# A token tower with attention: one accumulator bank, three score buffers, keys and queries moved by DMA

## The edit

- One accumulator bank for both head groups: a head's 25 columns of values hold 9 of its own and 16 zeros for the other group. Banks 0 to 5 are three score buffers, bank 6 the accumulator, bank 7 serves all other work.
- In a step both pairs of scores are issued, then the values of two steps before.
- For spans 1 to 3 the bf16 parts go to DRAM by DMA and come back as spread keys and queries; span 0 keeps the matmuls.
- Slice sums are made with the 66 row columns as weights and 512 slice columns moving, and stay in that orientation; the sums of span 2 are made inside the loop.
- The first norm of tokens 1024 to 2047 is moved into the loop and in part to GpSimd; all work between the steps has new places.

```diff
-        vals = sb("vals", [P, TILES, H, VW])
+        vals = sb("vals", [P, TILES, HG, VS])
...
-        LOGITS_AT, MAX_AT, EXP_AT = (14, 15, 17, 18), (15, 16, 18, 20), (17, 18, 20, 22)
-        SUM_AT, TURN_AT = (19, 21, 22, 24), (22, 24, 26, 28)
+        TURN_OUT, ATT_AT, PROJ_AT, NORM_AT, X2_AT = 2, 4, 5, 6, 9
+        LOGITS_AT, MAX_AT, EXP_AT = (10, 12, 14, 16), (11, 13, 15, 17), (12, 14, 16, 18)
+        SUM_AT, TURN_AT = (13, 15, 17, 19), (18, 19, 20, 21)
+        SUMS_AT = (23, 25, 27, 29)
         BY_HEAD = (TILES - 3, TILES - 1)
-        TOKENS_AT = [None, 5, 10, 15]
-        LIFTS = [(TOKENS_AT[c] + 2 + g, "k", c, g) for c in range(1, SPANS) for g in range(2)]
...
+        TOKENS_AT = [None, 2, 9, 14]
...
+            def parts_out(c, part):
+                sp.dma_start(parts_dram[c, part].rearrange("i d x t -> x (i d) t"), parts[:, c, part, :]
+                             ).then_inc(outs[part], 16)
+
+            def keys_in(c, slot, run):
+                sp.wait_ge(outs[run - 1], 16 * c)
+                for i in range(2):
+                    at = HALF * i + DH * slot
+                    sp.dma_start(Ks[at:at + DH * run, c, :, :].rearrange("p a t -> p (a t)"),
+                                 parts_dram[c, 0:run, i, :, 4:8].rearrange("a d x t -> a d (x t)")
+                                 ).then_inc(S[f"k_in{c}"], 16)
...
+                keys_in(c, 5, 1)
+                keys_in(c, 3, 2)
+                keys_in(c, 0, 3)
+                sp.wait_ge(S["q_set"], 1)
+                for part, slot, run in ((0, 0, 3), (1, 3, 2), (2, 5, 1)):
+                    queries_in(c, part, slot, run)
...
             def scores(n, pr):
...
-                if s >= 2:
-                    pe.wait_ge(S["exp_done"], s - 1)
+                if s == 2:
+                    pe.wait_ge(S["k_ok"], HEAD_PAIRS)
+                if s >= SCORE_BUFS:
+                    pe.wait_ge(S["exp_done"], s - SCORE_BUFS + 1)
...
-                    t = mm(bank(2 * pr + i), Ks[rows, J // 4, pair, J % 4 * P:(J % 4 + 1) * P], Qs[rows, c, pair, :],
-                           start=True, stop=True)
+                    t = mm(bank(2 * (s % SCORE_BUFS) + i), Ks[rows, J // 4, pair, J % 4 * P:(J % 4 + 1) * P],
+                           Qs[rows, c, pair, :], start=True, stop=True)
...
-                    t = mm(ps[32 * j:32 * j + VW, 6 + g, :], vals[:, J, HG * g + j, :], prob[:, s, j % 2, :],
-                           start=(n == first[grp]), stop=(n == last[grp]), skip_group_check=True)
+                    t = mm(ps[32 * j:32 * j + VM, PV_BANK, :], vals[:, J, j, VW * g:VW * g + VM], prob[:, s, j % 2, :],
+                           start=(n == SPAN_STEPS * c), stop=(n == SPAN_STEPS * c + SPAN_STEPS - 1),
+                           skip_group_check=True)
...
-                    for a in range(4):
-                        t = mm(bank(b)[:, a * P:a * P + V + 2], wn[:, s, a * P:(a + 1) * P],
-                               xa[:, 4 * c + s, 0:V + 2], start=(s == 0 and a == 0), stop=(s == 3 and a == 3),
-                               skip_group_check=True)
+                t = mm(bank(UNDER)[0:V + 2, :], xa[:, k, 0:V + 2], wn[:, s, :], start=(s == 0), stop=(s == 3))
...
                     if n < ATT_STEPS:
                         scores(n, 0)
+                        scores(n, 1)
                     if n >= LAG:
                         values(n - LAG)
-                    if n < ATT_STEPS:
-                        scores(n, 1)
                     under(n)
...
             c = SPANS - 1
-            slice_sums(c - 1, 5, [0])
-            att_turned(c, 0)
-            slice_sums(c - 1, 5, [1])
-            projection(c, 1)
-            slice_sums(c - 1, 5, [2, 3])
-            keep_clock(7, 10)
+            keep_clock(3, 4)
+            att_turned(c, 2)
+            projection(c, 3)
...
+            dve.wait_ge(S["norm_mm"], 1)
+            v.reciprocal(norm_r, bank(1)[0:V + 2, :]).then_inc(S["norm_ok"], 1)
```

More of the change, by code:

```diff
@@ L48 @@
 VW = DH + 1
+GROUP_ROW = 2 * DH
+VM = GROUP_ROW + VW
+VS = GROUP_ROW + 2 * VW
+SCORE_BUFS = 3
+PV_BANK, UNDER = 6, 7
 FAST_RANGE = 40.0
@@ L293, in _, with queries_in @@
             sp.dma_start(pk["corner"][:, :], packs["corner"]).then_inc(S["corner_in"], 16)
+            outs = [S["out0"], S["out1"], S["out2"]]
+            def parts_out(c, part):
[8 more added lines that the diff above has]
+                                 ).then_inc(S[f"k_in{c}"], 16)
+            def queries_in(c, part, slot, run):
+                for i in range(2):
+                    at = HALF * i + DH * slot
+                    sp.dma_start(Qs[at:at + DH * run, c, :, :].rearrange("p a t -> p (a t)"),
+                                 parts_dram[c, part, i, :, 0:4].rearrange("d x t -> d (x t)").unsqueeze(0)
+                                 .to_broadcast([run, DH, HEAD_PAIRS * SPAN])).then_inc(S[f"q_in{c}"], 16)
+            sp.wait_ge(S["k_set"], 1)
+            for c in range(1, SPANS):
+                sp.wait_ge(S["p0_ok"], c)
+                parts_out(c, 0)
+                sp.wait_ge(S["mid_ok"], c + 1)
+                parts_out(c, 1)
+                sp.wait_ge(S["parts_ok"], c + 1)
+                parts_out(c, 2)
+                keys_in(c, 5, 1)
[4 more added lines that the diff above has]
+                    queries_in(c, part, slot, run)
             sp.wait_ge(S["path_ok"], 1)
@@ L564, in scores @@
                 s = 2 * n + pr
-                pair = 2 * g + pr
-                if c == 0:
-                    pe.wait_ge(S["k_ok"], HEAD_PAIRS * (J // 4) + pair + 1)
+                pair = 2 * pr + g
+                if c == 0 and J < 4:
+                    pe.wait_ge(S["k_ok"], 2 * g + pr + 1)
+                elif c == 0 and J % 4 == 0:
+                    pe.wait_ge(S[f"k_in{J // 4}"], 16 * 6)
                 if n == 0:
@@ L582, in values @@
                 c, g, J = steps[n]
-                grp = 2 * c + g
                 if c == 0:
                     pe.wait_ge(S["v_ok"], J // 4 + 1)
[L586 to L589, removed]
+                if n == 0:
+                    pe.wait_ge(S["q_ok"], 2)
+                elif n == SPAN_STEPS * c:
+                    pe.wait_ge(S["osb_ok"], c)
                 pe.wait_ge(S["exp_done"], 2 * n + 2)
@@ L666, in under @@
                     if n == TOKENS_AT[c]:
-                        rows_turned(c)
+                        rows_turned(c, UNDER)
                     if n == TOKENS_AT[c] + 1:
[L669 to L672, removed]
+                        queries_keys(c, UNDER)
+                    if n == TOKENS_AT[c] + 2:
+                        value_rows(c, UNDER)
                 c, at = n // SPAN_STEPS - 1, n % SPAN_STEPS
                 if 0 <= c < SPANS - 1:
[L676 to L681, removed]
+                    if at == TURN_OUT:
+                        turn(c)
+                    if at == ATT_AT:
+                        att_turned(c, UNDER)
+                    if at == PROJ_AT:
+                        projection(c, UNDER)
+                    if at == X2_AT:
+                        x2_turned(c, UNDER)
                     for s in range(4):
@@ L684, in under @@
                         if at == LOGITS_AT[s]:
-                            slice_logits(k, 5 - s % 2, k - 1 if s >= 2 else 0)
+                            slice_logits(k, UNDER, k if s >= 1 else 0)
                         if at == TURN_AT[s]:
[L687 to L692, removed]
@@ L694, in general @@
-            def general(c):
[L696 to L704, removed]
-                                       start=True, stop=True)
-                            t.then_inc(S["row_scores"], 1)
-                            pe.wait_ge(S["row_prob"], u + 1)
-                            for J in range(TILES):
-                                t = tr(bank(4 + J // 4)[:, J % 4 * P:(J % 4 + 1) * P], row_s[:, J * P:(J + 1) * P],
-                                       ident)
-                            t.then_inc(S["row_T"], 1)
-                            pe.wait_ge(S["rowT_ok"], u + 1)
-                            for J in range(TILES):
-                                t = mm(bank(0)[:, 0:VW], rowT[:, J * P:(J + 1) * P],
-                                       vals[:, J, bass.ds(2 * pair + i, 1), :], start=(J == 0), stop=(J == TILES - 1))
-                            t.then_inc(S["row_pv"], 1)
@@ new lines, in under @@
+                            weights_turned(k, UNDER, k if s >= 1 else 0)
+                        if at == SUMS_AT[s]:
+                            slice_sums(k)
+            def general(c):
+                for g in range(2):
+                    with pe.Fori(0, 2) as pr:
+                        with pe.Fori(0, 4) as q:
+                            pe.wait_ge(S["row_fixed"], 16 * c + 8 * g + 4 * pr + q + 1)
+                            for i in range(2):
+                                rows = slice(HALF * i, HALF * i + HALF)
```

(165 more changed lines are left out.)

388 lines of the change are left out of this document (179 added, 209 removed).

## The computation

```python
qkv = (x @ qkv_w + qkv_b).reshape(Bw, Nw, 3, nh, dh)
q, k, v = (qkv[:, :, 0], qkv[:, :, 1], qkv[:, :, 2])
attn = jnp.einsum('bnhd,bmhd->bhnm', q * scale, k)
...
attn = jax.nn.softmax(attn + bias[None], axis=-1)
out = jnp.einsum('bhnm,bmhd->bnhd', attn, v).reshape(Bw, Nw, Cd)
return out @ proj_w + proj_b
...
slice_weights = jax.nn.softmax((x_mid @ W_slice + b_slice) / temp, axis=-1)
slice_norm = slice_weights.sum(axis=2)
slice_token = jnp.einsum('bhnc,bhng->bhgc', fx_mid, slice_weights)
slice_token = slice_token / (slice_norm[..., None] + 1e-05)
```

## Where the time went without the edit

| | before |
|---|---|
| median of 3 runs | 423.38 us (423.14 to 425.75) |
| profiled execution, its own time | 425.0 us |
| its span in the trace | 423.2 us |
| TensorE matmuls busy | 379.3 us (90%) |
| ScalarE busy | 289.8 us (68%) |
| VectorE busy | 176.5 us (42%) |
| chain that ended last | PE 62%, ACT 15%, DVE 11%, issue 10% |
| first and last score matmul start | 82.1 us, 365.3 us |

### One profiled run, no edit

The page is one execution under the profiler, slowest core; times in us unless marked ns, Lnnn a source line. Parts: engine busy times, 40 slices in busy tenths (PEclk is TensorE's granted clock), DMA queues, the critical chain, the costliest instruction groups (busy, mean ns, idle before and its releaser), DMA issues.

```text
span 423.2 us, 6620 instructions
## 1 busy us (share of the span) xinstructions
PE 379.3 (90%) x2578; PEld 163.5 (39%) x2578; DVE 176.5 (42%) x555; ACT 289.8 (68%) x362; POOL 27.2 (6%) x30
## 2 busy tenths in 40 slices
PE   6789898798988999999899999999999989779885
PEld 6566787512222112222124222222422222177862
DVE  4556648795255122253610153531132352125641
ACT  1135545475676999998996998999699999601411
POOL 1500012000000000000200000020000020000200
PEclk9999999979799999999999999999999999958999
DMA  8400000000000000000000000000000000000002
GB/s 272 101 2 0 2 1 2 0 0 2 2 0 0 2 2 2 0 2 0 2 1 2 2 0 2 0 2 1 2 2 0 2 0 2 2 4 0 2 2 50
DMA packets 3459, 4.94 MB, mean 12 GB/s; under 512 B 2272, under 2 KB 2528, under 8 KB 3424
## 3 DMA queue, kind: packets, MB, share of 16 engines
q1 hardware_dynamic: 3424, 4.47, 3.7%
HBM read 3.95 MB, written 0.52 MB: 11 GB/s over the span
## 4 chain that ended last, share of the span: by engine, by line
PE 62%; ACT 15%; DVE 11%; issue 10%; DMA 1%; POOL 0%; ACTq 0%; DVEq 0%
PE ps L595 19%; ACT prob L1387 13%; PE ps L576 13%; PE ps L657 4%; PE ps L359 4%; PE ps L638 3%; PE ps L529 3%; PE ps L433 2%; PE ps L818 2%; PE ps L622 1%; PE ps L603 1%; PE ps L516 1%; PE ps L646 1%; ACT wn L1377 1%; DVE wT L943 1%
## 5 line engine op out<-in xcount | busy, mean ns | idle before, releaser
L1387 ACT ACTIVATE prob<-ps 128x1024 f32<-128x1024 f32 x256 | 244.9, 1026 | 34.8 <-PE ps L576 34.1
L595 PE MATMUL ps<-prob,vals 128*9 128x512 f32 x1024 | 137.1, 608 | 0.1
L576 PE MATMUL ps<-Qs,Ks 64*128 64x512 bf16 x512 | 96.6, 393 | 15.6 <-ACT prob L1387 11.9
L576 PEld LDWEIGHTS ps<-Qs,Ks 64*128 64x128 bf16 x512 | 24.9, 93 | 160.5 <-ACT prob L1387 95.1
L343 POOL TENSOR_TENSOR wn<-wn,s 128x512 f32<-128x512 f32 x15 | 15.5, 1042 | 314.9 <-DVE s L1115 314.8
L359 PE MATMUL ps<-pack_early 128*128 128x128 f32 x222 | 31.4, 299 | 4.4 <-DMA pack_early<-in_early 4.2
L359 PEld LDWEIGHTS ps<-pack_early 128*128 128x128 f32 x222 | 30.1, 214 | 5.5 <-DMA pack_early<-in_early 4.2
L595 PEld LDWEIGHTS ps<-prob,vals 128*9 128x9 f32 x1024 | 15.2, 88 | 31.8 <-issue 28.9
L1377 ACT ACTIVATE wn<-wn 128x512 f32<-128x512 f32 x14 | 8.9, 635 | 23.0 <-DVE wn L1107 23.0
L1125 DVE COPY wT<-ps 128x512 f32<-128x512 f32 x12 | 8.3, 692 | 33.1 <-PE ps L646 33.1
L657 PE MATMUL ps<-xa,wn 128*128 128x66 f32 x128 | 18.9, 313 | 3.4 <-issue 3.1
(11 more groups left out here) (227 smaller groups left out, 333.7 us busy)
## 6 DMA issues: line engine op xcount, KB each, us to landing
pack_msg<-in_msg SPq DMA_DIRECT2D x1, 682.0 KB, 7.0
pack_ffn<-in_ffn SPq DMA_DIRECT2D x1, 612.0 KB, 7.1
pack_corner<-in_corner SPq DMA_DIRECT2D x1, 516.0 KB, 9.6
xT<-in_ids SPq DMA_DIRECT2D x2, 256.0 KB, 4.4
out<-prob SPq DMA_DIRECT2D x2, 256.0 KB, 3.0
pack_early<-in_early SPq DMA_DIRECT2D x1, 393.5 KB, 3.4
pack_mlp<-in_mlp SPq DMA_DIRECT2D x1, 384.0 KB, 5.9
folds<-in_fx SPq DMA_DIRECT2D x1, 256.0 KB, 9.5
```

The lines of the kernel that those rows point to most:

```text
L576: t = mm(bank(2 * pr + i), Ks[rows, J // 4, pair, J % 4 * P:(J % 4 + 1) * P], Qs[rows, c, pair, :], start=True, stop=True)
L595: t = mm(ps[32 * j:32 * j + VW, 6 + g, :], vals[:, J, HG * g + j, :], prob[:, s, j % 2, :], start=(n == first[grp]), stop=(n == last[grp]) ...
L1387: a(prob[:, s % PROBS, :, :], ps[:, 2 * pr:2 * pr + 2, :], ACT.Exp).then_inc(S["exp_done"], 1)
```

## Timing with the edit

Change in run time: -0.71%.

| | before | after |
|---|---|---|
| median | 423.35 us (422.37 to 426.50, 8 runs) | 420.68 us (419.05 to 421.99, 8 runs) |
| ratio to before | | 0.9929, 95% interval 0.9902 to 0.9957 |
| span of the profiled execution | 423.2 us | 418.5 us |
| TensorE matmuls busy | 379.3 us (90%) | 369.9 us (88%) |
| ScalarE busy | 289.8 us (68%) | 283.9 us (68%) |

The kernel is 0.7% faster: 2.7 us where 23 us were forecast. All ratios here are of runs in the chip's faster state; the only two slower ones (428.21 and 429.37 us) are among the ten runs with the old order within a step.

The account below looks back on a forecast made before the run. The prediction took ScalarE's exponentials, and in later spans TensorE's equally long work, as the bound: 423.4 - 10 (first span) - 9 (later spans) - 4 (tail) = 400 us, 8 times in 10 between 391 and 412 us.

Parts of the forecast that it names:

- First span: First 64 exponentials of the attention loop: forecast 67 us, 10 less, if keys return from DRAM within their eight steps.
- the 20 evictions taken off VectorE: First span: keys and queries by DMA remove 20 evictions from VectorE that stood between tokens and scores.
- Later spans: Attention loop after the first span: TensorE's work as long as ScalarE's, 66 to 67 us each, 9 less in all.
- Tail: After the loop: 32 slice-sum matmuls move into the loop; norm wait, perhaps lower clock, and 512-column reciprocal added; 4 us less net.
- The way to a slower kernel: In the loop: one bank makes work wait for VectorE's reads, some 16 times a span at 1 us; with late keys, 430 us.
- late keys: First span: second half of the slower-kernel case, keys arriving late hold up the span; 430 us together with the one-bank waits.
- the saved matmuls: Keys and queries by DMA take 72 of the 96 lifting matmuls, 9 us, off TensorE.

## Afterwards

### Why the prediction was wrong

The forecast was 400 us, 23 us less, in a range of 391 to 412 us; measured were 420.7 us for 423.4 us. The direction was right and the size was not. **The main cause of the small gain is the first span of attention: the keys that now come through DRAM arrive late, in part because a fill on GpSimd (constants written into 6144 columns of the queries' rows) holds up VectorE on the way to them.** TensorE stood 12.4 us before the ninth step and 2.5 us before a later block. With the first span scored with keys already at hand and the fill moved behind GpSimd's norm the kernel took 402.0 us in place of 420.7 us, and the first span 66.6 us in place of 83.9 us. A second, smaller loss in the tail went with it; a larger gain in the later spans than forecast hid part of both.

- **First span: "67 us, 10 less, if the keys come back from DRAM within their eight steps".** This is the step that failed, by its condition, which I named without adding up its chain. The forecast was that a DRAM round trip would fit into the time of the eight steps that use the first keys. The chain after the tokens' rows are turned: a copy of 0.7 us; 4.3 us of moments and reciprocal roots for late rows, put ahead on VectorE (1.9 us of them after TensorE's product was ready at 94.8 us); a read of the product (0.7 us); the three parts, 8.6 us; then 9.7 us from the last part to the scores (out to DRAM, in by six transfers that one queue issues in turn, landing). Before, the same way by matmuls and evictions took 7.7 us from the copy of the turned rows (95.84 us) to the scores (103.53 us); now it takes 24.0 us (91.71 to 115.72 us). Of the 16.3 us more, the way through DRAM makes 8.0 (9.7 us, where lifting and eviction took 1.7), the three parts 6.3 (8.6 for 2.3 us), and what stands before them 2.1. Of the time that the first eight steps fill, only some 12 us were left then (TensorE reached the wait at 103.3 us). Two smaller things in the same step: the first span was taken as 77 us before and was 79.3 us, and the 20 evictions taken off VectorE are 24, of which 16 stood in the first span.
- **What I did not see at all: GpSimd against VectorE.** A bf16 cast on VectorE took 5.41 us in place of 0.43 us while GpSimd copied 6144 columns (5.76 us), and was back at 0.43 us when that copy was moved; an operation with two inputs in SBUF took 1.64 us in place of 0.69 us beside another GpSimd operation. Moving the copy alone gave 417.8 us, with TensorE's first wait for keys at 7.3 us in place of 12.4. The Trainium skill, page "SBUF — State Buffer", section "Who interferes with whom", says that GpSimd shares a port pair with VectorE, that it is held for a whole instruction and the other engine blocks, and that casts on VectorE are among those that can need it; by that rule, the trace agrees: the cast ended 0.3 us after GpSimd's copy.
- **The late rows.** The first norm of tokens 1024 to 2047 was moved into the loop and partly to GpSimd, which finished at 112.5 us. This was hidden behind the wait for keys; with the keys at hand and the fill left in place the kernel took 409.9 us and TensorE waited 5.7 us for these rows instead. With the fill moved as well, GpSimd finished the rows 5 us earlier, this wait was gone, and the kernel took 402.0 us.
- **Before the loop.** The first exponential starts 2.2 us later, where I had forecast nothing. The same contention costs 1.1 us: GpSimd now also fills the keys' rows, so that its next operation runs at 23.18 to 25.08 us, beside VectorE's five additions for the messages, which take 2.88 us in place of 1.77 us. A lower clock costs 2.3 us: from 60 to 65 us TensorE was granted 0.50 after and 1.00 before, with the same matmuls, and what started 0.4 us later at 52.5 us starts 2.7 us later at 65.8 us. Small gains elsewhere take back 1.2 us. The drop stands in all seven traces of the changed kernel and its edits (0.50 to 0.69) and not in the one of the kernel before; which part of the change brings it about was not tested.
- **Later spans: "66 to 67 us each, 9 less in all".** The mechanism was right and the size too small: 63.6 us each, 14.3 us less (from 68.3 us each, where I had taken 70). The forecast rested on both engines needing about 64 us a span, and both terms were too large. TensorE's: four score matmuls in a row take 0.54 us in place of two times 0.32 us, which I had left out, so 32 steps of 1.52 us and 13.4 us of other work are 62.0 us. ScalarE's: I took 0.96 us an exponential, busy time over count, but in a row without gaps they start every 0.90 us, so 64 of them and four slice exponentials at 0.5 us are 60 us. The spans measured lie 1.6 us above TensorE's own time, so TensorE is now the nearer limit. The third buffer carries this gain: with two buffers the later spans took 215.3 us in place of 190.7 us and the kernel 443.2 us. With the third buffer but the old order of a step they took 194.6 us (423.5 us in all), so with three buffers the order adds 4 us.
- **Tail: "4 us less net".** It became 2.8 us longer. The sums of the third span did leave, and the rows were turned 2.1 us sooner, counted from the last exponential. The forecast had TensorE wait there for VectorE's norm; in the profiled run the norm was ready at 373.8 us, and TensorE was still in 16 filler matmuls (3.4 us) at a granted clock of 0.50 until 376.0 us. Behind that, two terms of the sum were missing or too small. A reciprocal over 512 columns takes 3.37 us. I had named it and not priced it, though one over 16 columns took 0.26 us and one over 8 columns 0.20 us, which is 7.5 ns a column more and so about 4 us for 512. TensorE stood idle for it, and the matmuls behind ran at the lower clock: with a copy in the reciprocal's place (so without the division) the kernel took 416.0 us, and the two stretches behind the turn were 1.9 and 1.8 us shorter. The last sums are also dearer: seven pairs of matmuls over 512 columns stand in the chain with 6.2 us, where 32 matmuls over 66 columns had stood with 3.9 us.
- **The way to a slower kernel: one bank for all work, each piece waiting for VectorE's read.** It did not come. From 170 to 355 us, over the later spans, the trace lists no wait of TensorE's matmuls at all: VectorE's reads of the bank never held them up. The second half of that sentence, late keys, did come, and cost what is told above. (The 430 us given for both do not follow from the terms named: 16 waits of 1 us in each of three spans are 48 us.)

Not tried: the keys of later tiles by matmuls within the changed kernel, a faster way for the parts through DRAM, and two buffers with the old order of a step. How the 9.7 us divide between issue and landing was read from one chain only.

### What to carry to other kernels

When work is taken off a busy engine and given to DMA, add up the new way from producer to consumer, with every instruction queued ahead on the engines it crosses, against the steps that it has; the saved matmuls count only if that sum fits. A long fill on GpSimd belongs where VectorE has nothing on the critical path. Before a change of the order in a software pipeline, count the buffers: the new order was worth 4 us with three, while with two the changed kernel was 22.5 us slower than with three, though its TensorE had the same work.

### What the runs showed of the hardware

- VectorE's bf16 cast of 128x512 took 5.41 us in place of 0.43 us beside GpSimd's copy of 128x6144, and a subtraction with two SBUF inputs 1.64 us in place of 0.69 us beside a GpSimd addition.
- VectorE's reciprocal over 66x512 from PSUM took 3.37 us, 6.6 ns a column; a copy of 66x512 from PSUM in its place takes 0.69 us.
- ScalarE's exponentials of 128x1024 last 1.02 us alone and start every 0.90 us in a row without gaps.
- Four score matmuls in a row (64x512, bf16) take TensorE 0.54 us, two of them between other matmuls 0.32 us.
- TensorE's clock was granted at 0.66 from 395 to 400 us, after TensorE had stood idle 2.0 us for the reciprocal, and at 1.00 there with a copy in its place.
- After TensorE had stood idle for 12.4 us its clock was granted at 0.83 on average from 115 to 130 us: the first eight value matmuls took 1.85 us in the chain in place of 0.99 us, as at 1.2 for 2.4 GHz.
- Value matmuls with 25 output columns took what those with 9 took (138.4 and 137.1 us for 1024).
